# Feed-forward up projections of a fused fp32 block: seven products of quarters in place of eight

## The chip, the cores and the metric

The kernel runs on one core of a Trainium2 chip. The time is the device time of one execution in microseconds, as the median of several; the profile is of one further execution. The metric is that time, lower is better.

## What is computed

The input is x, 2 rows of 2048 tokens with 512 features, in fp32. Four residual steps follow each other; the third is the one that the change touches:

```
x = x + x @ W0[cat] + b0                            # category, per row
x = x + (x @ A[lang]) @ B[lang] + emb[lang]         # low rank, per row
# gated feed-forward, an expert and a shared one, D = 512, FF = 2048
expert_out = (gelu(z @ Wi0[e]) * (z @ Wi1[e])) @ Wo[e]
share_out  = (gelu(z @ sWi0)  * (z @ sWi1))  @ sWo
gate_in = concat(expert_out[:, 0], share_out[:, 0])  # token 0 of the row only
w = softmax(relu(gate_in @ g0) @ g1)
x = x + expert_out * w[0] + share_out * w[1]
# tail: causal averages, gates, soma (gelu), traces, a 512x512 product, layer norm
```

## The kernel before

The tokens are worked through in 4 blocks of 1024 (two for each row of x), each as two halves of 512 tokens. A tensor lies on the chip as 4 tiles of 128 features x 512 tokens for each half. Every fp32 product is made of three matmuls in a rounded format, high x low, low x high and high x high (`three`, L541 to L545), so each operand is kept as a high part and the rest (low part).

For each block TensorE first makes the category and low-rank product (together one matrix) that gives z, then the feed-forward, then the tail. The feed-forward is cut into 8 groups of 512 columns of FF, 4 of the expert and 4 of the shared one. A group has 8 steps (2 halves x 4 tiles of 128 columns). A step is 12 matmuls for the gate tile, 12 for the linear tile and 12 for the down projection of an earlier step, whose four output tiles gather in PSUM banks 0 to 3 over four steps. The gate tiles use PSUM banks 4 and 5, the linear tiles 6 and 7.

Around TensorE:
- ScalarE takes the gelu of the gate tile (L880) and copies the product as the high part `p_hi` (L884).
- VectorE multiplies the linear tile in PSUM by the gelu (`prod`, L1203), subtracts for the low part (`p_lo`, L1207), adds the gathered down tiles into `acc` (L1172), and takes the column of token 0 into `gate_in` (L1178, L1181), which the mixing gate at the end of the feed-forward needs (L1192 to L1198, then matmuls, a softmax, and `w_col`, L1230; from it z2, the sum of both results, is made, L1242).
- GpSimd splits each weight quarter, a high copy (L425) and a subtraction (L429). SyncE loads the weights into `raw_a`, `raw_b` (gate and linear) and `raw_c` (down).

The order of work on each engine is written out in the code; engines wait for each other by counting semaphores. At the end of a block (the seam) the tail of its second half stands beside the category product of the next block: on TensorE `z2_rows(1)`, `out_rows(1)` and then the next block's `category(1)`; on VectorE the four layer norms of the second half (L1333 to L1346). Their results replace what lies in PSUM.

## Time and profile before

| | us |
|---|---|
| median of 3 runs (2756.09 to 2756.8) | 2756.48 |
| the profiled execution's own time | 2757.23 |
| its span on the core | 2755.4 |
| TensorE busy in that span, 11952 matmuls | 2701.0 |
| VectorE, ScalarE and GpSimd busy | 1091.4, 607.7, 1001.9 |

The span runs from the first instruction to the last; the execution's own time has 1.8 us around it. The mean granted clock of TensorE in the span is 0.994 of full speed.

### The profile page before, as it was taken

The page shows a single profiled execution, that of the slowest core. Times are in us where ns is not written, and L with a number is a line of the kernel's source. Part 1 is how long each engine was busy: PE and PEld are TensorE (multiplying, and loading weights), DVE is VectorE, ACT ScalarE, POOL GpSimd, SP SyncE. Part 2 cuts the span into 40 slices and gives each one's busy share as a digit, 9 for nine tenths or more (in the row PEclk, how much of TensorE's full clock was granted, in tenths as well). Part 3 has the DMA queues.
Part 4 walks back from the last instruction along what each step waited for, and adds up shares of the span by engine and source line. Part 5 has one row for each costly group of instructions (what it writes and reads, how often), then busy time and mean ns, then how long its engine had stood idle before and what let it go on. Part 6 is the DMA issues. An engine that isn't in the chain of part 4 may idle for free. (4 is left out here: it accounts for less than half of the span.)

```text
span 2755.4 us, 31480 instructions
## 1 busy us (share of the span) xinstructions
PE 2701.0 (98%) x11952; PEld 2227.1 (81%) x11952; DVE 1091.4 (40%) x1566; ACT 607.7 (22%) x942; POOL 1001.9 (36%) x841
## 2 busy tenths in 40 slices
PE   6999999999999999999999999999999999999998
PEld 5888888887788888888878888888878888888886
DVE  5333222267622222236842223223674222222377
ACT  3111111134311111114331111111442111111142
POOL 4655554400444444440044444442005444444100
PEclk8999999999999999999999999999999999999999
DMA  6323221042311111103231111111322111111220
GB/s 216 108 104 102 103 84 46 0 138 108 107 61 46 46 46 46 46 16 122 107 124 47 46 46 46 46 46 35 137 102 94 47 46 46 46 46 46 62 92 31
DMA packets 112906, 198.23 MB, mean 72 GB/s; under 512 B 7286, under 2 KB 40566, under 8 KB 108470
## 3 DMA queue, kind: packets, MB, share of 16 engines
q1 hardware_dynamic: 112822, 197.11, 20.8%
q8 instruction: 52, 0.85, 0.1%
q14 instruction: 32, 0.26, 0.0%
HBM read 174.03 MB, written 23.07 MB: 72 GB/s over the span
## 5 line engine op out<-in xcount | busy, mean ns | idle before, releaser
L1203 DVE TENSOR_TENSOR prod<-ps,act 128x512 f32<-128x512 f32 x256 | 176.7, 690 | 1092.0 <-PE ps L545 987.3
L543 PE MATMUL ps<-z_hi,w_lo_a 128*128 128x512 f32 x1280 | 500.3, 391 | 9.8 <-DVE z_lo L1312 6.5
L544 PE MATMUL ps<-z_lo,w_hi_a 128*128 128x512 f32 x1280 | 499.0, 390 | 0.0
L545 PE MATMUL ps<-z_hi,w_hi_a 128*128 128x512 f32 x1280 | 498.6, 390 | 0.0
L545 PE MATMUL ps<-z_hi,w_hi_b 128*128 128x512 f32 x1152 | 448.3, 389 | 0.7 <-issue 0.7
L543 PE MATMUL ps<-z_hi,w_lo_b 128*128 128x512 f32 x1152 | 448.6, 389 | 0.0
L544 PE MATMUL ps<-z_lo,w_hi_b 128*128 128x512 f32 x1152 | 448.2, 389 | 0.0
L425 POOL TENSOR_TENSOR w_hi_a<-raw_a,ones_col 128x512 fp32r<-128x512 f32 x128 | 133.3, 1042 | 776.2 <-PE ps L545 763.2
L543 PE MATMUL ps<-p_hi,w_lo_c 128*128 128x512 f32 x1024 | 399.3, 390 | 0.0
L545 PE MATMUL ps<-p_hi,w_hi_c 128*128 128x512 f32 x1024 | 398.5, 389 | 0.0
L544 PE MATMUL ps<-p_lo,w_hi_c 128*128 128x512 f32 x1024 | 398.4, 389 | 0.0
L880 ACT ACTIVATE act<-ps 128x512 f32<-128x512 f32 x256 | 153.2, 598 | 940.7 <-PE ps L545 940.7
L884 ACT ACTIVATE p_hi<-prod 128x512 fp32r<-128x512 f32 x256 | 162.0, 633 | 795.9 <-DVE prod L1203 784.0
L1207 DVE TENSOR_TENSOR p_lo<-prod,p_hi 128x512 fp32r<-128x512 f32 x256 | 244.7, 956 | 205.1 <-ACT p_hi L884 205.1
L473 POOL TENSOR_TENSOR rstd<-mean_var,neg_half 128x1 f32<-128x1 f32 x32 | 17.6, 551 | 759.5 <-DVE mean_var L1338 759.5
L543 PEld LDWEIGHTS ps<-z_hi,w_lo_a 128*128 128x128 f32 x1280 | 240.7, 188 | 64.6 <-DVE z_lo L1312 7.7
L545 PEld LDWEIGHTS ps<-z_hi,w_hi_a 128*128 128x128 f32 x1280 | 240.8, 188 | 50.4
L544 PEld LDWEIGHTS ps<-z_lo,w_hi_a 128*128 128x128 f32 x1280 | 240.8, 188 | 49.7
L545 PEld LDWEIGHTS ps<-z_hi,w_hi_b 128*128 128x128 f32 x1152 | 216.2, 188 | 46.0 <-issue 1.1
L543 PEld LDWEIGHTS ps<-z_hi,w_lo_b 128*128 128x128 f32 x1152 | 216.2, 188 | 44.9
L544 PEld LDWEIGHTS ps<-z_lo,w_hi_b 128*128 128x128 f32 x1152 | 216.2, 188 | 44.7
L1172 DVE TENSOR_TENSOR acc<-ps,acc 128x512 f32<-128x512 f32 x256 | 165.9, 687 | 172.0 <-PE ps L545 172.0
(166 smaller groups left out, 3124.8 us busy)
## 6 DMA issues: line engine op xcount, KB each, us to landing
raw_b<-Wi_in SPq DMA_DIRECT2D x16, 1024.0 KB, 7.3
raw_a<-Wi_in SPq DMA_DIRECT2D x16, 1024.0 KB, 5.1
raw_c<-Wo_in SPq DMA_DIRECT2D x16, 1024.0 KB, 5.4
raw_a<-sWi_in SPq DMA_DIRECT2D x16, 1024.0 KB, 5.0
raw_b<-sWi_in SPq DMA_DIRECT2D x16, 1024.0 KB, 7.2
raw_c<-sWo_in SPq DMA_DIRECT2D x16, 1024.0 KB, 5.3
wide<-xT_in SPq DMA_DIRECT2D x8, 1024.0 KB, 5.7
wide<-g_in SPq DMA_DIRECT2D x4, 2048.0 KB, 9.5
```

The costliest lines, as they stand in the source:

```text
L425: ins = pool.tensor_tensor(part(w_hi, s), part(raw, s), ones, ALU.mult)
L473: pool.tensor_tensor(rstd[:, i % 2, :], mean_var[:, i % 2, 1:2], neg_half[:, :], ALU.pow).then_inc(rstd_ready, 1)
L543: pe.matmul(dst, w[1], v[0], start=first, stop=False)
L544: pe.matmul(dst, w[0], v[1], start=False, stop=False)
L545: return pe.matmul(dst, w[0], v[0], start=False, stop=last)
L880: act.activation(act2[:, s % 2, :], ps[:, H_BANK + s % 2, :], ACT.Gelu_apprx_tanh).then_inc(gelu_ready, 1)
L884: act.activation(p_hi[:, s % 2, :], prod[:, s % 2, :], ACT.Copy).then_inc(p_hi_ready, 1)
L1172: dve.tensor_tensor(dst, ps[:, O_BANK + m, :], src, ALU.add).then_inc(acc_done, 1)
L1203: dve.tensor_tensor(prod[:, s % 2, :], ps[:, L_BANK + s % 2, :], act2[:, s % 2, :], ALU.mult).then_inc(p_ready, 1)
L1207: dve.tensor_tensor(p_lo[:, s % 2, :], prod[:, s % 2, :], p_hi[:, s % 2, :].bitcast(F32), ALU.subtract).then_inc(p_lo_ready, 1)
```

## The change

The up projections of gate and linear are cut in another way. A unit of work, called a quad here, is 256 columns of FF for all 1024 tokens of the block, so a block has 16 quads. The 512 x 256 weight is seen as 2 x 2 quarters (256 features x 128 columns), z as 2 x 2 quarters (256 features x 512 tokens), and the 2 x 2 product is made with seven products of quarters and sums of quarters before and behind (the scheme of Strassen in Winograd's form), in place of eight.

- **TensorE.** In a quad, pass 0 (gate) and pass 1 (linear) of 7 products x 6 matmuls each stand one behind the other, in the banks 5, 6, 7, 4; behind them come both halves of the down projection of the quad before (24 matmuls each, banks 0 to 3). Before, the down matmuls stood between the up matmuls of every step.
- **VectorE.** For each pass 7 sums of a PSUM tile and an SBUF tile, for each quad 4 products gate x linear and 4 subtractions `p_lo`, both now with two inputs in SBUF, 8 additions into `acc`, and the token-0 column.
- **GpSimd.** 4 sums of weight quarters (256 columns each) for each matrix and quad, the low parts of all 7 operands (1792 columns in one operation) and of the down weights (1024 columns). The high copies move to ScalarE (1792 and 1024 columns).
- **ScalarE.** For each pass a copy of the first product out of PSUM (`copy_first`), for each quad 4 gelu, now on SBUF, 4 `p_hi`, and the high copies.
- **Block start.** Sums of z quarters T1 to T4 with their high and low parts (8 sums and 10 low parts on VectorE, `combos`), before the first pass. The category product of the next block's second half stands on TensorE ahead of `z2_rows(1)` and `out_rows(1)`, and the layer norms of the second half on VectorE behind `combos`.
- **Set-up.** The loads of the second row's condition come earlier; the split of the tail's weights for storing goes one part for each quad of the first block.
- Token 0's columns and the first half of the gate's terms are added at each quad and behind quad 13 (`gate_terms(0)`), the rest in the last quad.

```diff
+            def combine(s, blk, q):
+                n = blk * PASSES + 2 * q + s
+                a11, a12, a22, a21, s1, s2, s4 = (raw[s][:, i, :] for i in range(PRODUCTS))
+                pool.wait_ge(raw_loaded[s], blk * (NQ * ONE_DMA) + q * ONE_DMA + ONE_DMA)
+                pool.tensor_tensor(s1, a21, a22, ALU.add).then_inc(combined, 1)
+                pool.tensor_tensor(a21, a11, a21, ALU.subtract).then_inc(combined, 1)
+                pool.wait_ge(combined, n * 4 + 1)
+                pool.tensor_tensor(s2, s1, a11, ALU.subtract).then_inc(combined, 1)
+                pool.wait_ge(combined, n * 4 + 3)
+                pool.tensor_tensor(s4, a12, s2, ALU.subtract).then_inc(combined, 1)
+            def up_rest(s, blk, q):
+                pool.wait_ge(up_hi_ready, blk * PASSES + 2 * q + s + 1)
+                pool.tensor_tensor(flat(w_lo[s])[:, 0:OPERANDS], raw[s][:, :, :].rearrange("p s n -> p (s n)"),
+                                   flat(w_hi[s])[:, 0:OPERANDS].bitcast(F32), ALU.subtract).then_inc(up_split, 1)
+            def down_rest(blk, q, side):
+                pool.wait_ge(down_hi_ready, blk * NQ + q + 1)
+                at = slice(2 * side, 2 * side + 2)
...
+                def quad(q, side):
+                    if not (isinstance(q, int) and q == NQ - 1):
+                        combine(0, blk, q + 1)
+                    down_rest(blk, q, side)
+                    if isinstance(q, int) and q == NQ - 1:
+                        return
+                    up_rest(0, blk, q + 1)
+                    combine(1, blk, q + 1)
+                    if isinstance(blk, int) and blk == 0 and 1 <= q <= 2 * PRE:
+                        part_rest(q - 1)
+                    up_rest(1, blk, q + 1)
...
+            def product(bank, s, operand, b):
+                for k in range(2):
+                    w = (operands(w_hi[s], operand, k), operands(w_lo[s], operand, k))
+                    mm = three(ps[:, bank, :], w, b(k), first=(k == 0), last=(k == 1))
+                mm.then_inc(up_done, 1)
...
+            def up(s, blk, q, first=False):
+                n = blk * PASSES + 2 * q + s
+                pe.wait_ge(up_split, n + 1)
...
+                else:
+                    pe.wait_ge(sum_ready, n * SUMS - 1)
...
+                else:
+                    pe.wait_ge(sum_ready, n * SUMS)
...
+                product(X2, s, S3, lambda k: t_parts(T3, k))
+                product(X3, s, S1, lambda k: t_parts(T1, k))
+                pe.wait_ge(first_copied, n + 1)
...
+            def down(blk, q, h, side, bank_waits, start=True, stop=True, tiles=((0, 0), (0, 1), (0, 2), (0, 3), (1, 0), (1, 1), (1, 2), (1, 3))):
+                for f, m in tiles:
+                    if m == 0:
+                        pe.wait_ge(p_lo_ready, (blk * NQ + q) * 4 + 2 * h + f + 1)
+                    if f == 0 and m == 0:
+                        pe.wait_ge(down_split, blk * NQ + q + 1)
+                    if f == 0:
+                        bank_waits(m)
+                    three(ps[:, O_BANK + m, :], weight(2, 2 * side + f, m), (p_hi[:, 2 * f + h, :], p_lo[:, 2 * f + h, :]),
...
+                def emptied(order):
+                    return lambda m: pe.wait_ge(acc_done, blk * EVACS + order * KT - KT + m + 1)
...
+                def quad(q, side, first=False):
+                    up(0, blk, q)
+                    up(1, blk, q)
+                    down(blk, q - 1, 0, 1 - side, results if first else emptied(2 * q - 2))
+                    down(blk, q - 1, 1, 1 - side, emptied(2 * q - 1))
...
+                def copy_first(s, q):
...
+                    if not (zero and start):
+                        if s:
+                            act.wait_ge(p_ready, (blk * NQ + q) * 4)
+                        else:
...
+                        act.wait_ge(t_lo_ready, blk * 10 + 2)
+                    act.wait_ge(up_done, n * PRODUCTS + 1)
...
+                def sums(s, q):
...
+                    def add(dst, bank, other, product, after=None):
+                        if after is not None:
+                            dve.wait_ge(sum_ready, n * SUMS + after)
+                        dve.wait_ge(up_done, n * PRODUCTS + product)
+                        dve.tensor_tensor(dst, ps[:, bank, :], other, ALU.add).then_inc(sum_ready, 1)
+                    def gated_up(i, order, value, after):
+                        if after is not None:
+                            dve.wait_ge(sum_ready, n * SUMS + after)
+                        dve.wait_ge(gelu_ready, at + order)
+                        dve.tensor_tensor(units[:, i, :], value, units[:, i, :], ALU.mult).then_inc(p_ready, 1)
+                    m1, other = (units[:, 0, :], act2[:, 2, :])[s], act2[:, 3, :]
+                    dve.wait_ge(first_copied, n + 1)
+                    add(u2, X[1], m1, 2)
+                    add(u3, X[2], u2, 3, 1)
+                    add((units[:, 3, :], other)[s], X[3], u3, 4, 2)
+                    if s:
+                        gated_up(3, 1, other, 3)
+                    add(u2, X[3], u2, 4)
+                    add(m1, X[0], m1, 5)
+                    if s:
+                        gated_up(0, 2, m1, 5)
+                    add((units[:, 2, :], u3)[s], X[1], u3, 6)
+                    if s:
+                        gated_up(2, 3, u3, 6)
+                    add((units[:, 1, :], u2)[s], X[2], u2, 7, 4)
+                    if s:
+                        gated_up(1, 4, u2, 7)
...
+                def low(q, order, i):
+                    n = (blk * NQ + q) * 4 + order
+                    dve.wait_ge(p_hi_ready, n)
+                    dve.wait_ge(p_ready, (blk * NQ + q) * 4 + 4)
+                    dve.tensor_tensor(p_lo[:, i, :], units[:, i, :], p_hi[:, i, :].bitcast(F32), ALU.subtract).then_inc(p_lo_ready, 1)
+                def emptied(ffn, out, h, m, first=False):
+                    dve.wait_ge(out_done, blk * (NQ * HV * DOWNS) + out * DOWNS + (KT + m + 1))
+                    dst = tile(acc[:, ffn], m, h)
+                    src = tile(acc[:, 1], m, h) if first else dst
+                    dve.tensor_tensor(dst, ps[:, O_BANK + m, :], src, ALU.add).then_inc(acc_done, 1)
+                def token0(ffn, q, first):
+                    dve.wait_ge(out_done, blk * (NQ * HV * DOWNS) + q * (HV * DOWNS) + DOWNS)
+                    total = gate_in[:, bass.ds(j, 1), ffn * KT:(ffn + 1) * KT].rearrange("p a k -> p (a k)")
+                    if first:
...
+                def quad(ffn, q, first=False, gate=False):
+                    sums(0, q)
+                    sums(1, q)
+                    low(q, 1, 0)
+                    token0(ffn, q - 1, first)
+                    for m in range(KT):
+                        emptied(ffn, 2 * q - 2, 0, m, first and ffn == 0)
+                    low(q, 2, 2)
+                    for m in range(2):
+                        emptied(ffn, 2 * q - 1, 1, m, first and ffn == 0)
+                    low(q, 3, 1)
+                    for m in range(2, KT):
+                        emptied(ffn, 2 * q - 1, 1, m, first and ffn == 0)
+                    low(q, 4, 3)
...
+                if nxt:
+                    x_lo(1, blk + 1)
                 soma_gate(1, 0)
                 for m in range(1, KT):
                     soma_gate(1, m)
                     u_rest(1, m - 1)
                 u_rest(1, KT - 1)
                 if nxt:
-                    x_lo(1, blk + 1)
-                layer_norm(1, 0)
-                if nxt:
-                    z_rest(0, blk + 1)
-                for i in range(1, TT):
+                    z_rest(blk + 1)
+                    combos(blk + 1)
+                for i in range(TT):
                     layer_norm(1, i)

```

On VectorE, in the first feed-forward of before, the rows at the end of the first half of a group, with the wait of each in brackets (`acc` gathers the results, `out_done` counts finished down tiles, the semaphores `h_done`, `l_done` and `up_done` finished up tiles):

```order
L1203 TENSOR_TENSOR prod<-ps,act 128x512 [waits l_done,gelu_ready]
L1207 TENSOR_TENSOR p_lo<-prod,p_hi 128x512 [waits p_hi_ready,out_done]
L1178 COPY gate_in<-ps 128x4 [waits out_done]
L1172 TENSOR_TENSOR acc<-ps,acc 128x512 [waits out_done] x4
L1203 TENSOR_TENSOR prod<-ps,act 128x512 [waits l_done,gelu_ready]
```

In the changed kernel the rows of VectorE behind the last gate x linear product of a quad read:

```order
L1312 TENSOR_TENSOR units<-act,units 128x512 [waits gelu_ready,sum_ready]
L1336 TENSOR_TENSOR p_lo<-units,p_hi 128x512 [waits p_ready,p_hi_ready]
L1350 COPY gate_in<-ps 128x4 [waits out_done]
L1343 TENSOR_TENSOR acc<-ps,acc 128x512 [waits out_done] x4
L1336 TENSOR_TENSOR p_lo<-units,p_hi 128x512 [waits p_ready,p_hi_ready]
L1343 TENSOR_TENSOR acc<-ps,acc 128x512 [waits out_done] x2
L1336 TENSOR_TENSOR p_lo<-units,p_hi 128x512 [waits p_ready,p_hi_ready]
L1343 TENSOR_TENSOR acc<-ps,acc 128x512 [waits out_done] x2
L1336 TENSOR_TENSOR p_lo<-units,p_hi 128x512 [waits p_ready,p_hi_ready]
L1306 TENSOR_TENSOR act<-ps,units 128x512 [waits up_done,first_copied]
L1306 TENSOR_TENSOR act<-ps,act 128x512 [waits up_done,sum_ready]
L1306 TENSOR_TENSOR units<-ps,act 128x512 [waits up_done,sum_ready]
```

The four `p_lo`, which stood one in each step, stand between the additions of the two down halves of the quad before, and the next quad's sums behind them all.

On GpSimd, in the first block of before, the rows that split the weights, a quarter at a time (`quarter` operations are 128x4x128, `raw_a` and `raw_b` gate and linear, `raw_c` down):

```order
L425 TENSOR_TENSOR w_hi_a<-raw_a,ones_col 128x4x128 [waits l_done,h_done]
L425 TENSOR_TENSOR w_hi_b<-raw_b,ones_col 128x4x128
L429 TENSOR_TENSOR w_lo_a<-raw_a,w_hi_a 128x4x128 [waits w_hi_ready]
L429 TENSOR_TENSOR w_lo_b<-raw_b,w_hi_b 128x4x128
L425 TENSOR_TENSOR w_hi_c<-raw_c,ones_col 128x512 [waits out_done,raw_c_loaded]
L429 TENSOR_TENSOR w_lo_c<-raw_c,w_hi_c 128x512 [waits w_hi_ready]
```

In the changed kernel one quad of the first block reads as follows (L443 to L448 are the sums of weight quarters, L453 and L460 the low parts, L465 belongs to the split of the tail's weights):

```order
L443 TENSOR_TENSOR raw_a<-raw_a 128x256 [waits raw_a_loaded]
L444 TENSOR_TENSOR raw_a<-raw_a 128x256
L446 TENSOR_TENSOR raw_a<-raw_a 128x256 [waits combined]
L448 TENSOR_TENSOR raw_a<-raw_a 128x256 [waits combined]
L460 TENSOR_TENSOR w_lo_c<-raw_c,w_hi_c 128x1024 [waits down_hi_ready]
L453 TENSOR_TENSOR w_lo_a<-raw_a,w_hi_a 128x1792 [waits up_hi_ready]
L443 TENSOR_TENSOR raw_b<-raw_b 128x256 [waits raw_b_loaded]
L444 TENSOR_TENSOR raw_b<-raw_b 128x256
L446 TENSOR_TENSOR raw_b<-raw_b 128x256 [waits combined]
L448 TENSOR_TENSOR raw_b<-raw_b 128x256 [waits combined]
L465 TENSOR_TENSOR wide<-wide 128x1024 [waits part_hi]
L453 TENSOR_TENSOR w_lo_b<-raw_b,w_hi_b 128x1792 [waits up_hi_ready]
```

The high copies are gone from GpSimd, and the subtractions are 2 to 3.5 times as wide as before.

On VectorE at the seam of before, the rows from the last tail tile (L1325) to the second layer norm (L1333 is its first row, L1346 its last; L1104 and L1099 are the low parts of x and z of the next block):

```order
L1325 SCALAR_TENSOR_TENSOR c_lo<-acc,c_hi 128x512 [waits u_hi_ready,ln_in_done] x2
L1104 TENSOR_TENSOR z_lo<-wide,z_hi 128x4x512 [waits x_hi_ready]
L1333 BN_STATS stat<-ps 128x6 [waits ln_in_done]
L1336 BN_AGGR mean_var<-stat 128x2 [waits stat_ready,consts_loaded]
L1338 TENSOR_SCALAR mean_var<-mean_var 128x1 [waits mv_ready]
L1339 SCALAR_TENSOR_TENSOR act<-ps,mean_var,gamma 128x512
L1346 SCALAR_TENSOR_TENSOR wide<-act,rstd,ps 128x512 [waits stored_0,scaled_ready,rstd_ready]
L1099 TENSOR_TENSOR z_lo<-acc,z_hi 128x4x512 [waits z_hi_ready]
L1333 BN_STATS stat<-ps 128x6 [waits ln_in_done]
```

In the changed kernel the end of `combos` (L1212 sums, L1222 low parts) and the first layer norm (L1535 on) read:

```order
L1222 TENSOR_TENSOR t_lo<-acc,t_hi 128x512 [waits t_hi_ready]
L1222 TENSOR_TENSOR c_lo<-acc,c_hi 128x512 [waits t_hi_ready] x2
L1222 TENSOR_TENSOR c_lo<-units,c_hi 128x512 [waits t_hi_ready] x2
L1222 TENSOR_TENSOR t_lo<-acc,t_hi 128x512 [waits t_hi_ready]
L1222 TENSOR_TENSOR z_lo<-acc,z_hi 128x512 [waits t_hi_ready] x2
L1535 BN_STATS stat<-ps 128x6 [waits ln_in_done]
L1538 BN_AGGR mean_var<-stat 128x2 [waits stat_ready,consts_loaded]
L1540 TENSOR_SCALAR mean_var<-mean_var 128x1 [waits mv_ready]
L1541 SCALAR_TENSOR_TENSOR act<-ps,mean_var,gamma 128x512
```

All eight sums and ten low parts stand ahead of the first of the four layer norms, where before only one low part of x and, between two norms, one of z stood.

## Rows read from the trace of the kernel before

**Rows 1.** The page: busy us, share of the span, instructions of each engine

```profile
PE 2701.0 (98%) x11952; PEld 2227.1 (81%) x11952; DVE 1091.4 (40%) x1566; ACT 607.7 (22%) x942; POOL 1001.9 (36%) x841
```

**Rows 2.** Stretches: start:end us, busy us (instructions) of five engines, clock, DMA share

```profile
67.19:592.11 524.92, 524.83 (x2323) 433.82 (x2322) 161.26 (x216) 88.44 (x140) 254.61 (x196) 1.00 0.24 81
...
592.11:742.61 150.50, 145.34 (x644) 119.31 (x645) 108.86 (x160) 60.27 (x91) 19.14 (x20) 0.99 0.30 108
...
742.61:1266.95 524.34, 524.34 (x2323) 433.49 (x2321) 154.49 (x216) 88.37 (x140) 219.17 (x181) 1.00 0.16 53
```

**Rows 3.** Timeline of one step: start, length, engine, line, operation [idle before]

```profile
802.45 0.39 PE L543 MATMUL ps<-p_hi,w_lo_c 128*128 128x512 f32 x1
...
802.72 0.69 DVE L1203 TENSOR_TENSOR prod<-ps,act 128x512 f32<-128x512 f32 x1 [5.53 <-PE ps L545]
...
810.61 0.39 PE L543 MATMUL ps<-p_hi,w_lo_c 128*128 128x512 f32 x1
```

**Rows 4.** Groups by line and shape: xcount, busy us, mean ns of one

```profile
L1207 DVE TENSOR_TENSOR p_lo<-prod,p_hi 128x512 fp32r<-128x512 f32 x256 | 244.7, 956 | 205.1 <-ACT p_hi L884 205.1
...
L880 ACT ACTIVATE act<-ps 128x512 f32<-128x512 f32 x256 | 153.2, 598 | 940.7 <-PE ps L545 940.7
...
L884 ACT ACTIVATE p_hi<-prod 128x512 fp32r<-128x512 f32 x256 | 162.0, 633 | 795.9 <-DVE prod L1203 784.0 <-PE ps L545 11.9
...
L832 ACT ACTIVATE z_hi<-acc 128x2048 fp32r<-128x2048 f32 x8 | 15.3, 1916 | 0.4
```

**Rows 5.** GpSimd subtractions by shape: ns shortest/median/longest

```profile
L450 POOL TENSOR_TENSOR c_lo<-trace,c_hi x10: 2391/2399/2717, 86.6 to 356.7; 128x1024 fp32r<-128x1024 f32 x10
...
L429 POOL TENSOR_TENSOR w_lo_b<-raw_b,w_hi_b x128: 1268/1289/1591, 41.8 to 2550.9; 128x512 fp32r<-128x512 f32 x128
```

**Rows 6.** Timeline of VectorE and GpSimd, 160 to 166 us

```profile
161.46 2.40 POOL L450 TENSOR_TENSOR c_lo<-trace,c_hi 128x1024 fp32r<-128x1024 f32 x1
...
161.88 2.53 DVE L1207 TENSOR_TENSOR p_lo<-prod,p_hi 128x512 fp32r<-128x512 f32 x1 [0.83 <-ACT p_hi L884]
```

**Rows 7.** Timeline of VectorE, 845 to 850 us

```profile
846.32 0.16 DVE L1181 TENSOR_TENSOR gate_in<-ps,gate_in 128x4 f32 x1 [0.17 <-PE ps L545]
...
846.43 2.49 DVE L1172 TENSOR_TENSOR acc<-ps,acc 128x512 f32<-128x512 f32 x4
```

**Rows 8.** Timeline where a wait of TensorE ends, 1380 to 1382 us

```profile
1380.55 0.69 DVE L1312 TENSOR_TENSOR z_lo<-wide,z_hi 128x512 fp32r<-128x512 f32 x1 [0.62 <-ACT z_hi L966]
...
1381.29 0.50 PE L543 MATMUL ps<-z_hi,w_lo_a 128*128 128x512 f32 x1 [3.27 <-DVE z_lo L1312]
...
1381.63 0.39 PE L544 MATMUL ps<-z_lo,w_hi_a 128*128 128x512 f32 x1
```

**Rows 9.** The two stretches behind that wait, columns as in group 2

```profile
1381.30:1384.00 2.70, 2.70 (x8) 2.18 (x9) 0.00 (x0) 2.70 (x5) 0.00 (x0) 0.66 0.53 72
...
1384.00:1387.00 3.00, 3.00 (x11) 2.35 (x11) 0.20 (x1) 1.96 (x4) 0.00 (x0) 0.74 1.02 383
```

**Rows 10.** Timeline at the end of the first feed-forward

```profile
585.95 0.38 PE L697 MATMUL ps<-gate_s,ones_row 1*128 1x2 f32 x2
...
588.82 0.15 DVE L1230 COPY w_col<-ps 128x2 f32<-128x2 f32 x1
...
592.11 0.47 PE L543 MATMUL ps<-z_hi,w_lo_a 128*128 128x512 f32 x1
```

**Rows 11.** Timeline of VectorE at the first seam between two blocks

```profile
728.84 0.69 DVE L1333 BATCH_NORM_STATS2 stat<-ps 128x6 f32<-128x512 f32 x1
...
729.91 0.74 DVE L1339 SCALAR_TENSOR_TENSOR act<-ps,mean_var,gamma 128x512 f32<-128x512 f32 x1
...
731.41 0.69 DVE L1333 BATCH_NORM_STATS2 stat<-ps 128x6 f32<-128x512 f32 x1
...
748.32 0.69 DVE L1203 TENSOR_TENSOR prod<-ps,act 128x512 f32<-128x512 f32 x1 [11.14 <-PE ps L545]
```

**Rows 12.** Timeline of ScalarE there, the last category tile

```profile
742.92 0.69 ACT L826 ACTIVATE acc<-ps,c_col 128x512 f32<-128x512 f32 x1 [1.98 <-PE ps L545]
```

More of the change, by code:

```diff
@@ L399, in _ @@
             body(NBLK - 1, False)
+            for i in range(TT):
+                sp.wait_ge(stored[i], NBLK * HV * ONE_DMA)
         @block.gpsimd
@@ L519, in body @@
+                up_rest(1, blk, 0)
+                quad(0, 0)
+                if isinstance(blk, int) and blk == 0:
+                    for q in range(1, NQ - 1):
+                        quad(q, q % 2)
+                else:
+                    with pool.Fori(0, NQ // 2 - 1) as g:
+                        quad(2 * g + 1, 1)
+                        quad(2 * g + 2, 0)
+                quad(NQ - 1, 1)
                 for i in range(TT):
@@ L613, in _ @@
             corrections(1)
-            category(1, 0, lambda m: pe.wait_ge(c_ready, 2), range(3, KT))
+            category(1, 0, lambda m: pe.wait_ge(z_ready, m + 1), range(3, KT))
             pe.wait_ge(m_ready, BATCH * KT)
+            pe.wait_ge(c_ready, BATCH)
             pe.wait_ge(setup_dve, 5)
-            def up_part(s, bank, slot, done):
-                h, f = divmod(s, KT)
-                for k in range(KT):
-                    mm = three(ps[:, bank + s % 2, :], weight(slot, k, f), zed(k, h), first=(k == 0), last=(k == KT - 1))
-                mm.then_inc(done, 1)
@@ L818, in x_hi, with z_tiles @@
                 act.wait_ge(x_loaded[h], blk * ONE_DMA + ONE_DMA)
-                act.activation(half(z_hi, h), xs(h), ACT.Copy).then_inc(x_hi_ready, 1)
-            def z_tiles(h, blk, tiles=range(KT)):
+                act.activation(c_hi[:, :, :] if h and not (isinstance(blk, int) and blk == 0) else half(z_hi, h), xs(h), ACT.Copy).then_inc(x_hi_ready, 1)
+            def z_tiles(h, blk, tiles=range(KT), u_waits=None):
                 row = blk // BPB if isinstance(blk, int) else act.snap(blk // BPB)
@@ L890, in body @@
-                first, last = 0, NG - 1
-                z_tiles(1, blk, range(3 if isinstance(blk, int) and blk == 0 else 2, KT))
-                z_parts(1, blk)
-                for s in range(STEPS):
-                    ffn_step(first, s)
-                with act.Fori(1, last) as g:
-                    for s in range(STEPS):
-                        ffn_step(g, s)
-                for s in range(STEPS):
-                    ffn_step(last, s)
+                downs = blk * (NQ * HV * DOWNS)
@@ new lines, in gate_softmax, with w1_free @@
+                def gate_softmax():
+                    pass
+                def w1_free():
+                    if zero:
+                        act.wait_ge(cat_stored[1], 2 * ONE_DMA)
+                    else:
+                        act.wait_ge(ln_in_done, blk * (HV * TT))
+                up_hi(1, blk, 0, w1_free)
+                quad(0, 0)
+                if zero:
+                    for q in range(1, NQ - 1):
+                        quad(q, q % 2)
+                else:
+                    quad(1, 1)
+                    quad(2, 0)
+                    with act.Fori(1, NQ // 2 - 1) as g:
+                        quad(2 * g + 1, 1)
+                        quad(2 * g + 2, 0)
```

879 lines of the change are left out of this document (460 added, 419 removed).

## Prediction

> **What bounds the kernel now.** The page's first part comes first: TensorE is busy 2701.0 of 2755.4 us, the other engines 22 to 40% [rows 1]. So the time is TensorE's matmuls plus its few holes, and an engine beside it matters only where it makes a hole. The table of stretches says where the work lies: a feed-forward stretch is 524.92 or 524.34 us (the other two 525.33 and 524.46), TensorE busy in all of it at a granted clock of 1.00; between two such stretches lie 150.5 us [rows 2]. The timeline of one step gives the unit: 36 matmuls from 802.45 to 810.61, so 0.2267 us each; and VectorE takes up a tile 0.27 us after the next tile's first matmul has begun [rows 3]. A feed-forward stretch has 8 x 8 x 36 = 2304 such matmuls, 522.3 us: it holds nothing but them.
>
> **What is removed.** For 256 columns of FF the old way needs 96 up and 48 down matmuls, the new one 84 and 48. That is 12 for each quad, 16 x 4 quads: 768 x 0.2267 = 174.1 us of TensorE that bound the time wherever they stood. A quad is then 132 x 0.2267 = 29.9 us: each pass 9.52, each down half 5.44, one product (6 matmuls) 1.36.
>
> **What is added on the other engines.** VectorE's new sums read one PSUM and one SBUF tile, as `prod` did: 0.69, and behind each other 0.60 (4 in 2.49) [rows 3, 7]. ScalarE copies a PSUM tile in 0.60, an SBUF tile in 0.63, and 2048 columns in 1.92, so 1792 in 1.69 [rows 4]. GpSimd subtracts 512 columns in 1.29 and 1024 in 2.40 [rows 5]: on that line 256 take 0.73 and 1792 take 4.06, so a quad is 8 x 0.73 + 2.40 + 2 x 4.06 = 16.4 of its 29.9 us. VectorE has 14 sums and 8 additions (22 x 0.65) and 8 operations with both inputs in SBUF. These are the doubtful ones: a `p_lo` that began beside a GpSimd subtraction of 2.40 (161.46 to 163.86) ended at 164.41, 0.55 after it, and lasted 2.53; over all 256 the mean is 0.96 against about 0.69 alone [rows 4, 6]. So with two SBUF inputs VectorE stands still for what is left of the GpSimd operation. A 4.06 us one can thus cost about 4, and the eight lie between 6 and about 12 us a quad: 20 to 27 of 29.9 in all. No engine is the bound by its sum. What counts is the order in time.
>
> The rule behind this is in the Trainium skill, SBUF — State Buffer, "SBUF: two separate sides" and "Who interferes with whom": a VectorE operation with two SBUF inputs and a GpSimd operation that reads SBUF lock each other out for a whole instruction. The trace agrees (the 2.53 beside the 2.40), and it is the rule that speaks most against this change, which makes these GpSimd operations up to 3.5 times as long; what it would do is rival C.
>
> **A hole in every quad between the two down halves.** Counted from the start of a quad, half 0 of the old quad's down runs from 19.04 to 24.49, into banks 0 to 3, and half 1 wants the same banks at once. VectorE's order puts the token-0 column first, and that waits for all 8 steps of half 0, although bank 0 is complete after 5. So: seen at 24.76; token column 0.11 to the next start [rows 7]; the first addition 0.69, to 25.56; TensorE goes on 0.05 behind it and its first matmul takes 0.11 longer (VectorE ends 1381.24, TensorE 1381.29, next matmul 1381.63) [rows 8]: 25.72. The hole is 1.2 us. The banks behind it come each 0.6, faster than the 0.68 of a tile. In 14 quads a block (in the last the halves are woven otherwise): 17.2 us a block. If the granted clock should fall behind such holes it is dearer: behind a hole of 3.3 us it was 0.66 for 2.70 us and 0.74 for 3.00, which is 1.7 us lost [rows 9]; behind 1.2 us I find no row, and take nothing (rival D).
>
> **The edge in every quad.** The last `p_lo` of a quad falls into the next quad, as it stands behind all additions. GpSimd's 1792-column subtraction for the linear pass (its high copy waits for pass 1 to end) runs from about 27.1 to 31.15, and the second `p_lo`, wanted at 27.4, ends at 31.7; two additions, a `p_lo`, two additions, and the last `p_lo` (each may meet a 0.73 sum) follow, to about 35.5, which is 4.4 after the next quad's start at 31.1. ScalarE's first copy of the next quad overwrites what that `p_lo` reads: it ends at 4.4 + 0.1 + 0.6, and the fifth product wants its bank at 5.44. The slack is 0.1 to 0.3, the doubt of the 4.4 about 0.4 on either side; I put 0.1 a quad on it, 6 us in all.
>
> **Quad 1 of each block** has no such slack, as quad 0 has no down half behind it. There the 4.06 us subtraction begins at 23.3 (counted from quad 0's start) and ends at 27.4; the third `p_lo`, wanted at 23.6, ends at 27.9, the fourth at 28.5, the copy at 29.2; the fifth product wanted it at 24.5. The hole is about 4.9 us.
>
> **The gate.** The four `gate_terms` behind quad 13 are 4 x 0.7 = 2.85 us on VectorE (by the 0.74 of the nearest such operation [rows 11]) in front of the sums of quad 14; its sixth product needs the first of these at 4.4 + 2.85 + 0.75 = 8.0 and would start at 6.8: 1.2 us, 1.3 with the restart. At the end, the chain from the gate's last matmul to the soma product (0.65 to `w_col`, then 588.82 to 592.11, 3.29 [rows 10]) is 3.9 us, with 6 down matmuls beside it now, 1.4 us: 2.4 shows. The relu and the logits between them cost about 0.5. Together 2.9.
>
> **The seam, three times.** Before, the last category tile leaves ScalarE at 743.61, and VectorE is done with the norms and idle for 11.14 us until 748.32 [rows 11, 12]; the feed-forward starts at 742.61 [rows 2]. Now the category stands 48 matmuls (10.9 us) and some transposes earlier, so its last tile comes at about 731. Behind it `combos` still has 11 operations of about 0.7 and waits for ScalarE between: to about 741. Only then come the four layer norms, each 2.57 apart (728.84 to 731.41), and the last needs 1.8 to its scaling (728.84 to 729.91 + 0.74) [rows 11]: 741 + 3 x 2.57 + 1.8 = 750.5. TensorE's first pass waits for all four (they are read from its banks), so it starts near 750.8, 8.2 us later. An idle of that size also costs clock [rows 9], about 2 us, and 1.3 less of low-part work stands after it. I take 9 for each, 27 us.
>
> **The start.** The feed-forward begins at 67.19 [rows 2]. The set-up no longer loads the second row's condition late; against it, the first block's `combos` and ten parts of the tail's split beside GpSimd's work. No row prices this. From −10 to +10; I take −2.
>
> **Sum**, against the profiled execution's own 2757.2: −174.1; a block 17.2 + 4.9 + 1.3 + 2.9 = 26.3, four 105.2; edge 6; seams 27; start −2. 2757.2 − 174.1 + 105.2 + 6 + 27 − 2 = 2719.3. It lies 0.7 above the median of the runs shown, so 2719 stands for the median: 1.4% faster.
>
> **Rivals.** Within 0.2% (5.5 us) is about what a measurement can't tell from no change.
>
> A, the forecast: the holes are there at about these sizes. With the hole between the halves from 1.0 to 1.5, quad 1 from 2 to 6, the seam from 5 to 13, the start from −10 to +10 and the edge from 0 to 0.4 a quad: 2690 to 2750. Chance 0.52.
>
> B: VectorE does not hold TensorE inside the quads, since the banks come free sooner than I count. Then only seams, gate and half of quad 1 are left: 2757 − 174 + 27 + 4 x (4.2 + 2.5) = 2637 with the start at nothing; with 0.15 a quad 2645. Against it: the token column's wait for all 8 tiles, which nothing covers. Chance 0.09.
>
> C, slower: the lock makes the chain of VectorE and ScalarE longer than a quad of TensorE. The place is the last `p_lo` and the first copy behind it, with 0.1 to 0.3 us of slack. When a `p_lo` loses each meeting, or GpSimd loses and slides its 4.06 us subtraction later into the additions, D0, the 4.4 above, moves by 0.73 for each small sum met and by up to 4 for a large one. The gain left is 37 us over 56 quads: beyond 0.66 us more a quad the kernel is slower. With 1.5 more it is 2719 + 84 = 2803; with only 0.75 it is 2761. For it: the 2.53 of [rows 6]; against it: the mean of 0.96 in [rows 4] says most meetings are short. Chance 0.24 (0.06 of it ends within the 0.2%).
>
> D: the granted clock falls behind each hole of 1.2 us, as it did behind 3.3 us [rows 9]. At 1.7 to 2 us each, 56 times, about 2719 + 105 = 2824. Against it: the row behind which the clock fell is of an idle almost three times as long. Chance 0.05. The remaining 0.10 lies between B and A, 2645 to 2690.
>
> The likeliest is A, 2719, with its own range of 2690 to 2750. The range for all cases, 2645 to 2790, leaves out D, the upper third of C and the lower half of B: 0.05 + 0.08 + 0.05. Faster: A 0.51, B 0.09 and the stretch between 0.10, so 0.70; within 0.2%: 0.06 of C and 0.01 of A, 0.07; slower: the rest of C 0.18 and D 0.05, 0.23.
>
> **What would show it.** Matmuls 768 fewer, TensorE busy near 2530. In each quad's timeline an idle of about 1.2 on the first matmul of half 1, released by VectorE's `acc`; about 4.9 on quad 1's fifth product, released by ScalarE's copy; a feed-forward stretch of 16 x 29.9 + 26.3 + 1.5 = 507 against 524 before. At the seam, TensorE idle some 8 us behind VectorE's last layer norm, and a clock under 1 behind it. Wrong would be: holes on other products (sixth, or the first pass), `p_lo` with means far over 1.5 us, or a clock below 0.97 over the feed-forward.

## The result: 0.26% faster, where 1.4% was forecast

The changed kernel takes 2748.73 us (median of 12 runs, 2745.73 to 2751.10) against 2756.36 for the kernel before (12 runs); the ratio is 0.9974, 95% interval 0.9965 to 0.9983. The direction holds and the time lies in the wide range; the size does not hold, 8 us where 37 were forecast. The profiled execution took 2750.94 us with a span of 2749.1, against 2757.23 and 2755.4.

The engines' busy times on the page after, which answer to [rows 1]:

```profile
PE 2570.6 (94%) x11184; PEld 2093.6 (76%) x11184; DVE 2087.9 (76%) x2789; ACT 967.0 (35%) x1304; POOL 1202.5 (44%) x767
```

The 768 matmuls are gone (11952 to 11184), and they are worth 174 us. TensorE's busy time fell by only 130, since it ran more of them at the lower clock (below) and each hole stretches the matmuls at its edges, 0.3 us a quad; and its holes grew from 54 to 178 us. The stretches, as in [rows 2] (first feed-forward, seam, second to fourth feed-forward; the last column but two is the granted clock):

```profile
54.50:583.34 528.84, 494.71 (x2131) 402.21 (x2131) 410.32 (x522) 183.50 (x236) 301.57 (x177) 0.98 0.26 91
583.34:742.25 158.91, 144.99 (x644) 119.21 (x645) 126.47 (x178) 69.63 (x104) 17.88 (x18) 0.97 0.23 88
742.25:1259.39 517.14, 492.03 (x2131) 399.95 (x2131) 387.22 (x505) 166.31 (x215) 272.32 (x167) 0.99 0.17 59
...
1418.84:1938.26 519.42, 494.32 (x2131) 401.59 (x2131) 387.13 (x505) 166.32 (x215) 272.30 (x167) 0.98 0.17 59
...
2097.67:2612.26 514.59, 491.38 (x2131) 400.18 (x2131) 385.50 (x505) 166.62 (x215) 278.49 (x167) 0.99 0.17 59
```

A feed-forward stretch was forecast at 507 and is 515 to 519 in blocks 2 to 4; the first, 529, begins 13 us earlier than before and gives most of that back. The seam is 159 instead of 151, near the forecast. TensorE's waits, grouped by what ended them (total us, times, longest):

```profile
PE ps L523 <- DVE acc L1343: 60.8, 56, 1.7
PE ps L523 <- DVE act L1541: 30.9, 3, 10.4
PE ps L523 <- ACT units L922: 20.8, 4, 5.4
...
PE ps L523 <- ACT act L922: 11.2, 4, 2.9
...
PE ps L523 <- DVE c_lo L1222: 6.0, 1, 6.0
...
PE ps L523 <- DVE act L1306: 2.2, 4, 0.7
```

The first row is the hole between the down halves, 56 times 1.09 us. The second is the seam's layer norms, the third quad 1's fifth product. All three were forecast, near their sizes. The fourth was not: in each block a hole of 2.8 us in quad 14, on the first copy (L922) of pass 1.

**That hole starts in SyncE's queue.** SyncE, GpSimd, ScalarE and TensorE around quad 14 of the first block, from four timelines (start, length, engine, line, operation, and in brackets the idle time before it and what ended it):

```profile
507.65 0.38 SPq L291 DMA_DIRECT2D wide<-g_in  x1
508.08 0.50 SPq L295 DMA_DIRECT2D raw_a<-Wi_in  x1
...
514.38 0.74 POOL L443 TENSOR_TENSOR raw_a<-raw_a 128x256 f32<-128x256 f32 x1 [13.66 <-DMA raw_a<-Wi_in]
...
517.39 1.70 ACT L854 ACTIVATE w_hi_a<-raw_a 128x1792 fp32r<-128x1792 f32 x1 [4.63 <-POOL raw_a L448]
518.99 0.58 ACT L922 ACTIVATE act<-ps 128x512 f32<-128x512 f32 x1
...
519.62 0.80 PE L523 MATMUL ps<-z_hi,w_lo_b 128*128 128x512 f32 x1 [2.87 <-ACT act L922]
```

In the changed code SyncE loads the second half of g0 when the gate's first four terms are done, and the weights of quad 15 stand behind that wait. The terms end at 507.6, so the load is issued at 508.08. GpSimd had then idled 13.66 us; its sums, then ScalarE's high copy, then the first copy behind it in ScalarE's queue are late one after the other.

**The granted clock is the second part.** Quads 2 to 13 of the second block, with a hole of 0.98 to 1.35 us in each, and then stretches behind holes of 9.98 us (seam), 5.42 (quad 1), 2.87 (quad 14) and 0.85 (between the down halves):

```profile
802.54:1178.10 375.56, 362.74 (x1585) 296.35 (x1584) 291.98 (x373) 122.84 (x156) 214.26 (x132) 1.00 0.15 52
...
742.25:745.00 2.75, 2.75 (x7) 2.17 (x8) 0.60 (x1) 0.00 (x0) 2.75 (x1) 0.50 0.25 95
745.00:748.00 3.00, 3.00 (x10) 2.38 (x9) 0.32 (x1) 2.77 (x3) 1.10 (x2) 0.60 0.68 205
775.20:778.00 2.80, 2.80 (x7) 2.22 (x8) 2.49 (x4) 1.26 (x2) 2.72 (x3) 0.50 0.11 42
...
519.60:522.40 2.80, 2.77 (x7) 2.20 (x8) 2.69 (x4) 0.00 (x0) 2.80 (x1) 0.50 0.53 178
522.40:525.40 3.00, 3.00 (x9) 2.32 (x8) 2.97 (x4) 0.00 (x0) 3.00 (x4) 0.50 0.02 9
432.98:438.58 5.60, 5.60 (x24) 4.61 (x25) 5.60 (x4) 2.04 (x2) 4.12 (x2) 1.00 0.01 1
```

At half the clock (0.50 of full speed is the lower level, 1.2 GHz) 2.8 us of matmuls are 1.4 lost. The seam's hole costs 2.6 us beyond its length (2.2 and 2.4 at the other two seams), quad 1's 1.5 (2.7, 2.9 and 1.7 in the other blocks), the one of quad 14 2.9 (1.7, 3.0 and 1.6); the holes of 0.85 to 1.70 us between the halves cost nothing. Summed over stretches of 10 us, TensorE's busy time times (1 − clock) is 12.4 us before and 33.5 after.

### The profile page after: what moved, and what is told of

Read it like the earlier page. It is cut to its first block and busy times, and to the rows that moved or that the text cites. A ratio compares the mean times of both kernels' runs of the same rounds, so it can differ in the third digit from the quotient of the medians.

```text
span 2749.1 us, 33505 instructions
## 1 busy us (share of the span) xinstructions
PE 2570.6 (94%) x11184; PEld 2093.6 (76%) x11184; DVE 2087.9 (76%) x2789; ACT 967.0 (35%) x1304; POOL 1202.5 (44%) x767
## 5 line engine op out<-in xcount | busy, mean ns | idle before, releaser
L1306 DVE TENSOR_TENSOR act<-ps,act 128x512 f32<-128x512 f32 x576 | 389.4, 685 | 242.1 <-ACT act L922 189.0
L523 PE MATMUL ps<-p_hi,w_lo_c 128*128 128x512 f32 x1024 | 406.2, 397 | 60.8 <-DVE acc L1343 60.8
L1336 DVE TENSOR_TENSOR p_lo<-units,p_hi 128x512 fp32r<-128x512 f32 x256 | 401.9, 1572 | 34.6 <-ACT p_hi L957 29.9
L453 POOL TENSOR_TENSOR w_lo_b<-raw_b,w_hi_b 128x1792 fp32r<-128x1792 f32 x64 | 260.5, 4071 | 358.9 <-ACT w_hi_b L854 358.9
L453 POOL TENSOR_TENSOR w_lo_a<-raw_a,w_hi_a 128x1792 fp32r<-128x1792 f32 x64 | 260.8, 4075 | 266.6 <-ACT w_hi_a L854 266.6
L524 PE MATMUL ps<-z_lo,w_hi_a 128*128 128x512 f32 x768 | 303.2, 395 | 0.0
L525 PE MATMUL ps<-z_hi,w_hi_a 128*128 128x512 f32 x768 | 302.8, 394 | 0.0
L1312 DVE TENSOR_TENSOR units<-act,units 128x512 f32<-128x512 f32 x256 | 264.4, 1033 | 26.7 <-DVE act L1306 2.1
L523 PE MATMUL ps<-z_hi,w_lo_b 128*128 128x512 f32 x640 | 251.8, 393 | 11.2 <-ACT act L922 11.2
L524 PE MATMUL ps<-z_lo,w_hi_b 128*128 128x512 f32 x640 | 250.9, 392 | 0.0
L525 PE MATMUL ps<-z_hi,w_hi_b 128*128 128x512 f32 x640 | 250.7, 392 | 0.0
L460 POOL TENSOR_TENSOR w_lo_c<-raw_c,w_hi_c 128x1024 fp32r<-128x1024 f32 x64 | 153.8, 2403 | 121.6 <-ACT w_hi_c L860 121.6
```

The lines of the kernel that those rows point to most:

```text
L453: pool.tensor_tensor(flat(w_lo[s])[:, 0:OPERANDS], raw[s][:, :, :].rearrange("p s n -> p (s n)"), flat(w_hi[s])[:, 0:OPERANDS].bitcast(F32 ...
L460: pool.tensor_tensor(w_lo[2][:, at, :], raw[2][:, :, :], w_hi[2][:, at, :].bitcast(F32), ALU.subtract).then_inc(down_split, 1)
L523: pe.matmul(dst, w[1], v[0], start=first, stop=False)
L524: pe.matmul(dst, w[0], v[1], start=False, stop=False)
L525: return pe.matmul(dst, w[0], v[0], start=False, stop=last)
L1306: dve.tensor_tensor(dst, ps[:, bank, :], other, ALU.add).then_inc(sum_ready, 1)
```

## Experiments

Each starts from the changed kernel (2748.7) and is timed in three rounds unless said otherwise. Times of the kernel before beside them were 2755.0 and 2755.8.

**The load order (e1).**

```diff
                 loads(GATE_AT + 1, shared, QF)
+                loads(GATE_AT + 2, shared, QF)
                 sp.wait_ge(gate_term, blk * 2 * KT + KT)
                 load_g0(1)
-                loads(GATE_AT + 2, shared, QF)
```

> The weights of the last quad are loaded ahead of the wait for the gate's first terms, not behind it; nothing else changes. Theory: in the changed kernel that wait on SyncE's queue held back the load of the gate weights of the last quad, GpSimd and then ScalarE (whose high copy stands ahead of the first copy of pass 1) waited, and TensorE lost 2.7 to 2.9 us and then clock in each block. Then 4 x (2.8 + 0.3 + 1.4 of clock) = 18 us less: about 2731, and only the 0.5 us hole on the sixth product stays in quad 14. Rival, the prediction's own term: the hole comes from the gate's terms in front of the sums on VectorE, and the load is hidden: no change, 2749.

2743.70 us (2740.92 to 2744.95): 5 less, not 18. The hole on the first copy of pass 1 in quad 14 is gone, and another has come. One wait, then VectorE and GpSimd behind quad 13 of the second block, and last the same VectorE row in the changed kernel (first block):

```profile
PE ps L523 <- DVE act L1306: 11.0, 4, 2.8
...
1181.47 4.31 DVE L1375 SCALAR_TENSOR_TENSOR gate_acc<-wide,gate_in,gate_acc 128x512 f32<-128x512 f32 x3
...
1182.79 2.44 POOL L460 TENSOR_TENSOR w_lo_c<-raw_c,w_hi_c 128x1024 fp32r<-128x1024 f32 x1 [2.30 <-ACT w_hi_c L860]
...
505.30 2.33 DVE L1375 SCALAR_TENSOR_TENSOR gate_acc<-wide,gate_in,gate_acc 128x512 f32<-128x512 f32 x3
```

The three `gate_terms` with two SBUF inputs took 2.33 us in the changed kernel, where GpSimd stood idle for want of its weights. With the weights in time its subtraction runs from 1182.79 to 1185.23, the terms end 0.55 behind it, and the sixth product waits 2.7. Theory and rival were each half of it: the queue made one hole, and hid the one that the terms and the lock make.

**The gate's terms in two halves (e5).** As e1, and:

```diff
-                    quad(1, GATE_AT, gate=True)
-                    quad(1, GATE_AT + 1)
+                    quad(1, GATE_AT, gate=(0, 1))
+                    quad(1, GATE_AT + 1, gate=(2, 3))
```

> As e1 (the last quad's weights loaded early), and the gate's four first terms stand two behind quad 13 and two behind quad 14. In e1 the four lasted 4.8 us instead of 2.8, since GpSimd's subtraction of the down weights, no longer late itself, ran beside them, and the sixth product of quad 14 waited 2.8 us. Theory (the lock and the queue together make the price of the gate's terms): two terms of 1.2 to 2.4 us fit under the sixth product's start of 6.8 us in each quad, and the hole and the clock behind it go: 4 x (2.8 + 0.3 + 1.2) = 17 less than e1's 2744, about 2727. Rival: the terms are worth their own length wherever they stand: 2744.

2725.56 us (2724.88 to 2726.13), 18 less than e1 and 23 less than the changed kernel. No wait of TensorE on L1306 or on the copy of pass 1 is left among its waits. So the gate's terms and their load cost 23 us in four blocks, 5.8 each. The traces put all of it in quad 14: the four of them take 149.4 us together in the changed kernel, 141.5 in e1 and 124.6 here.

**The token column by bank (e2).**

```diff
-                    token0(ffn, q - 1, first)
                     for m in range(KT):
+                        token0(ffn, q - 1, first, m)
                         emptied(ffn, 2 * q - 2, 0, m, first and ffn == 0)
```

`token0` then waits for the fifth to eighth step of the half, one for each bank, and adds that bank's column.

> The token-0 column is taken bank by bank, right ahead of each bank's addition, so that the first addition no longer waits for all 8 steps of the half. Theory: the hole of 1.1 us between the halves (1.36 us a quad with its edges) is the whole price, and it goes: 56 x 1.3 = 73 less, about 2676. Rival: the order of the p_lo on VectorE is the next bound at once, since a quad that is 1.3 us shorter puts its end 1.3 us deeper into the next quad, past the fifth product's start: the hole moves there, and the gain is 0 to 30, 2720 to 2749.

2689.91 us (2688.57 to 2692.38), 59 less. Of the 56 holes ten are left:

```profile
PE ps L523 <- DVE acc L1343: 14.6, 10, 1.7
```

The 46 others went and did not come back elsewhere: 59 / 46 = 1.28 each. The rival fell: the hole did not move. In a quad of the second block VectorE and GpSimd show why:

```profile
971.90 0.68 DVE L1336 TENSOR_TENSOR p_lo<-units,p_hi 128x512 fp32r<-128x512 f32 x1
975.18 2.31 DVE L1336 TENSOR_TENSOR p_lo<-units,p_hi 128x512 fp32r<-128x512 f32 x1
...
972.87 4.07 POOL L453 TENSOR_TENSOR w_lo_b<-raw_b,w_hi_b 128x1792 fp32r<-128x1792 f32 x1 [6.56 <-ACT w_hi_b L854]
```

The second `p_lo` now starts 1 us ahead of GpSimd's long subtraction and does not meet it; the third meets it near its end. The mean of all `p_lo` falls from 1.57 to 1.16 us. The ten holes left are quads of the first block, and there the two engines show:

```profile
205.38 2.39 POOL L465 TENSOR_TENSOR wide<-wide 128x1024 f32<-128x1024 f32 x1
...
205.54 2.78 DVE L1312 TENSOR_TENSOR units<-act,units 128x512 f32<-128x512 f32 x1
```

A gate x linear product is held by the split of the tail's weights (it ends 0.55 us behind it), and the first `p_lo`, the token column and the addition come later behind it. That this makes the ten holes is read from the rows here; e8 changes that split.

**GpSimd in pieces (e3).**

```diff
-                pool.tensor_tensor(flat(w_lo[s])[:, 0:OPERANDS], ..., ALU.subtract).then_inc(up_split, 1)
+                for i in range(PRODUCTS):
+                    at = slice(i * PAIR, (i + 1) * PAIR)
+                    ins = pool.tensor_tensor(flat(w_lo[s])[:, at], raw[s][:, i, :], flat(w_hi[s])[:, at].bitcast(F32), ALU.subtract)
+                ins.then_inc(up_split, 1)
```

> GpSimd's subtraction of 1792 columns is made in seven pieces of 256. Theory (the lock): a p_lo then waits for at most one piece, 0.7 us, so the third and fourth p_lo behind quad 0 are no longer late and quad 1's hole of 5.4 us shrinks to about 2.5 with less clock lost behind it; the other quads keep their 1.1 us. Gain 4 x 3.5 = 14, about 2735; the mean p_lo falls from 1.57 to about 1.0 us. Rival: the p_lo wait for the p_hi of ScalarE, not for GpSimd: no gain, or 5 lost to GpSimd's longer total.

2728.97 us (2725.88 to 2730.50), 20 less. The four `p_lo` behind quad 0 of the second block, GpSimd's subtraction beside them and the group of all `p_lo` (xcount, busy us, mean ns), in the changed kernel:

```profile
767.62 6.81 DVE L1336 TENSOR_TENSOR p_lo<-units,p_hi 128x512 fp32r<-128x512 f32 x4
...
768.43 4.32 POOL L453 TENSOR_TENSOR w_lo_b<-raw_b,w_hi_b 128x1792 fp32r<-128x1792 f32 x1 [3.15 <-ACT w_hi_b L854]
...
L1336 DVE TENSOR_TENSOR p_lo<-units,p_hi 128x512 fp32r<-128x512 f32 x256 | 401.9, 1572 | 34.6 <-ACT p_hi L957 29.9
```

and with the pieces, followed by the group of all `p_lo` and TensorE's wait in quad 1:

```profile
761.18 3.58 DVE L1338 TENSOR_TENSOR p_lo<-units,p_hi 128x512 fp32r<-128x512 f32 x4
...
762.08 6.05 POOL L455 TENSOR_TENSOR w_lo_b<-raw_b,w_hi_b 128x256 fp32r<-128x256 f32 x7 [1.81 <-ACT w_hi_b L856]
...
L1338 DVE TENSOR_TENSOR p_lo<-units,p_hi 128x512 fp32r<-128x512 f32 x256 | 224.0, 878 | 37.6 <-ACT p_hi L959 33.5
...
PE ps L525 <- ACT units L924: 10.2, 4, 3.0
```

The four take 3.58 us, not 6.81, though GpSimd needs 6.05 for what took 4.32; the mean `p_lo` is 0.88 us (1.57 before); quad 1's hole is 2.6 on average (5.2 before). By the starts of the quads the four quads 1 are 13 us shorter together, hole and clock, and the four quads 14, whose holes shrink too, 11; 4 come back elsewhere. So the wait was GpSimd's operation, not ScalarE's `p_hi`. That a VectorE operation with two SBUF inputs waits for a whole GpSimd instruction is the rule of the Trainium skill, SBUF — State Buffer, "SBUF: two separate sides". The trace agrees: beside pieces of 0.74 us (median) the mean `p_lo` is 0.88 us, beside operations of 4.06 it was 1.57. The sums with one PSUM input (L1306, L1308 here) lasted 0.67 to 0.69 us in both kernels. That such an operation, with one SBUF input, does not contend with GpSimd stands in the same page of the Trainium skill, "Who interferes with whom"; the trace agrees by those 0.67 to 0.69 us.

**The layer norms by bank (e4).** In the first pass of a block,

```diff
-                        pe.wait_ge(scaled_ready, blk * (HV * TT))
+                        pe.wait_ge(scaled_ready, blk * (HV * TT) - TT + i)
```

with i = 1 to 4 ahead of the first four products (in the code by a helper, `norm(i)`), whose banks hold the four norms' rows in that order.

> The first pass of a block waits for each layer norm's bank apart, not for all four before its first product. Theory: the first three products run under the layer norms, the fourth starts where the first did: 3 x 4 = 12 us less, perhaps 15, about 2735; the clock behind stays low as long as before. Rival: the products fed one each 2.6 us keep the granted clock low for longer, and half of it is given back: about 2743.

2736.90 us (2735.05 to 2740.17), 12 less. The one wait of 10 us for the layer norms became several of 1 to 2 (the line is now L1548), and waits for the sums of the quad behind them (now L1313, 2.2 us in four in the changed kernel) came with them:

```profile
PE ps L523 <- DVE act L1548: 11.9, 10, 2.1
...
PE ps L523 <- DVE act L1313: 8.5, 11, 1.5
```

The rival's clock did not come: at the second seam the granted clock is 1.00 in every stretch of 4 to 5 us from 1398 to 1425, at the first it is 0.60 from 732 to 736 and 1.00 from there, at the third 0.51 from 2080 to 2083.5 and 1.00 from there, where the changed kernel shows 0.50 and 0.60 for 5.75 us behind its one long hole. That the gain is the 12 of the theory is partly luck. From the last quad's start to the next block's the three seams are 20 us shorter together, but the first two quads behind them give 15 of it back, so 5 are left there. Another 5.6 stand in quad 14, which the edit does not touch: its holes of 2.7 to 2.9 us are as long as before, but here only the last of the four has a lower clock behind it. Why the clock spared the others is not shown.

**The hole doubled (e6).** One profile and one time:

```diff
                     low(q, 1, 0)
+                    low(q, 2, 2)
                     token0(ffn, q - 1, first)
                     for m in range(KT):
                         emptied(ffn, 2 * q - 2, 0, m, first and ffn == 0)
-                    low(q, 2, 2)
```

> The second p_lo stands ahead of the token column, so that the hole between the down halves grows from 1.1 to about 2.3 us in 56 quads; everything else as in the changed kernel. Theory (a hole of over 2 us costs clock too, one of 1.1 us does not): each quad is 1.2 longer and loses 1.4 to 1.7 of clock behind it, 56 x 2.7 = 150 more, about 2900, with a granted clock of about 0.5 in the 2.8 us behind the hole. Rival: the clock falls only behind holes of 3 us and more, or not where they stand at equal distances: 56 x 1.2 = 67 more, 2816, at a clock of 1.00.

2874.72 us, 126 more. The first matmul behind one of the holes, and the stretches behind it:

```profile
1027.80 0.50 PE L523 MATMUL ps<-p_hi,w_lo_c 128*128 128x512 f32 x1 [2.19 <-DVE acc L1343]
...
1027.80:1030.60 2.80, 2.80 (x9) 2.20 (x10) 1.74 (x3) 0.14 (x1) 2.58 (x1) 0.67 0.00 0
1030.60:1035.00 4.40, 4.40 (x17) 3.58 (x16) 1.85 (x3) 0.63 (x1) 4.26 (x5) 0.82 0.33 119
1035.00:1054.00 19.00, 19.00 (x85) 15.75 (x84) 11.97 (x18) 6.78 (x9) 8.64 (x5) 1.00 0.13 42
```

The hole is 2.19 us, 1.1 longer, and behind it 2.80 x 0.33 + 4.40 x 0.18 = 1.7 us go by the clock; this quad is 34.0 instead of 31.3. So 1.1 us more of waiting cost 2.7 here. Of the 56 holes, 2.1 to 2.4 us long, 50 have such a stretch behind them and six have none. The longer holes are 63 of the 126 (123.6 in sum, from 60.8); TensorE's busy time grew by 68 (2638.9, from 2570.6), and some other holes shrank. This is rival D's mechanism; in the changed kernel no hole between the halves, 0.85 to 1.70 us, has a lower clock behind it.

**All mends together (e7)**, e2, e3, e4 and e5 in one kernel:

> e2, e3, e4 and e5 together: token column by bank, GpSimd in pieces, layer norms waited for by bank, loads early and gate terms in two halves. If their holes are separate the gains add: 59 (e2) + 20 (e3) + 12 (e4) + 22 (e1 and e5, if e5 is at 2727) = 113 less, about 2636. Rival: with the holes gone VectorE's chain is the bound in the quads, and half of it comes back: 2670 to 2690.

2642.51 us (2639.10 to 2642.76), 106 less than the changed kernel where the single gains add to 59 + 20 + 12 + 23 = 114. VectorE's chain does not become the bound: the rival's 2670 to 2690 did not come.

**The norms woven in, and the first block's split in pieces (e8).** As e7, with the first two layer norms ahead of T3's low parts and the other two ahead of T4's last and z's, and the split of the tail's weights in four pieces of 256 columns:

```diff
                 for j, k in ((T2, 0), (T2, 1), (T3, 0), (T3, 1), (T4, 1)):
+                    if between and (j, k) in ((T3, 0), (T4, 1)):
+                        between((T3, T4).index(j))
                     rest(t_sum(j, k), t_parts(j, k))
...
-                pool.tensor_tensor(part_raw, part_raw, part_hi_out, ALU.subtract).then_inc(part_split, 1)
+                for k in range(2):
+                    for h in range(2):
+                        at = slice(h * PAIR, (h + 1) * PAIR)
+                        ins = pool.tensor_tensor(part_raw[:, k, at], part_raw[:, k, at], part_hi_out[:, k, at], ALU.subtract)
+                ins.then_inc(part_split, 1)
```

> As e7, and the four layer norms at the seam stand between the low parts of combos, each pair ahead of the low parts that only later products need (three low parts, 2 us, move behind the norms); and the split of the tail's weights in the first block is made in four pieces of 256 columns, since it held back VectorE's products there and with them ten of the holes between the down halves (1.15 to 1.7 us in e2). Theory: 3 x 2 + 10 x 1.4 = 20 less than e7, about 2616. Rival: the seam waits for the layer norms themselves, which GpSimd's operations now meet, and the first block's holes come from ScalarE's copy of those weights: within 5 of e7.

2618.01 us (2616.38 to 2623.51), 24.5 less than e7; ratio to the kernel before 0.9506 (0.9490 to 0.9522). Its page and the former 56 holes:

```profile
PE 2537.5 (97%) x11184; PEld 2080.5 (80%) x11184; DVE 1894.0 (72%) x2957; ACT 967.4 (37%) x1304; POOL 1376.1 (53%) x1565
...
PE ps L529 <- DVE acc L1358: 1.7, 6, 0.3
```

It changed two things at once, but the traces of e7 and e8 divide the gain by place: from the first block's start to its last quad 470.7 became 456.7 us (14 less), and from each last quad to the next block 196.9, 195.4 and 195.5 became 193.4, 193.7 and 193.4 (7 less together). The holes of the first block are gone. This is the fastest version made, 5% below the kernel before: 138 of the 174 us that the matmuls are worth are now gained. What is left shows in its waits, quad 1's fifth product (11.0 us in four) and the seam's norms (8.9 in seven) among them.

## Why the prediction was wrong in size, step by step

**Right.** The matmuls removed (768) and their price. The hole in every quad between the halves: 1.23 plus 0.1 for the edge forecast, and twelve quads of the second block take 375.56 us, 31.30 each, 1.37 over their 29.92; the cause (the token column's wait for all 8 steps) is shown by e2 for 46 of the 56. Quad 1's fifth product, forecast 4.9, waits 5.2 on average, its cause (the lock) shown by e3. The seam, forecast at 9 with its clock, is 8.0 longer on average and loses 2.2 to 2.6 in the feed-forward behind it; e4 shows the wait. The edge held: the last `p_lo` ends about 4.2 us into the next quad (806.71 against a start at 802.54), forecast 4.4. Rival B fell, the holes are there. Rival C did not come about, though its lock is real and dear: the mean `p_lo` of 1.57 us is just over the 1.5 that I named as a sign against the forecast, and yet inside the slack. Of the other signs, the clock over the feed-forward is 0.98 to 0.99, above the 0.97 named; TensorE's busy time missed, 2571 in place of 2530.

**The step that failed first: the gate.** Four terms of 0.7 us in front of the sums of quad 14 were to hold its sixth product for "1.2 us, 1.3 with the restart". In the second block quad 14 takes 36.77 us against 31.30 for its neighbours: 5.5, not 1.3 (36.7 to 38.0 in the four blocks). What I priced is the VectorE end of it (0.5 us of hole). What I left out is, first, SyncE's queue: the new load of g0's second half waits for those terms, and the last quad's weights wait behind it. I counted the terms and not what is queued behind those who wait for them. Second, I put no lock on the terms and no clock behind the hole: with the queue mended, in e1, three terms last 4.31 us instead of 2.33, and quad 14 still costs 4.2 more than in e5, not 1.3. By the traces the quads 14 take 19 us more than forecast in the four blocks; by the times of e5 the gate's terms cost 23, 18 more than the 5.2 forecast.

**The second: quad 1 without its clock.** I took 4.9 for the hole and charged no clock, though [rows 9] had a loss of 1.7 us behind a hole of 3.3. Measured behind holes of 4.97 to 5.42 us: 1.5 to 2.9 more, and 0.3 for the matmuls at their edges. Beyond the other hole that every quad has, quad 1 costs 7.8 on average in place of 4.9, 11.5 us in four blocks. For the seam I did charge it, at 2 for 2.4 on average, and at 8.2 + 2 − 1.3 came out 1.4 short, 4 us in three. For the small holes I said that no row prices them and took nothing; that was right for 0.85 to 1.70 us. The trace of the kernel before did have rows on either side: behind holes of 1.52 and 1.67 us (706.35 and 2058.93) the clock is 1.00, behind those of 2.30 (681.17) and 2.24 (2033.65) it is 0.64 and 0.61 for 4 to 5 us, behind another of 2.24 (1356.01) 1.00.

**Smaller, and one the other way:** the gate's end was charged at 2.9 a block on top of the kernel before. The last quad holds 3.8 us beyond its 180 matmuls (40.8), but the stretches of before held 2.0 to 3.0 beyond their 2304 (522.3), which the forecast kept as well: only 1.3 were added, 6 us less in all. (The 507 named for a stretch leaves those 2.5 out; with them the same terms give 509.) The start gains 12.7 us and gives back 9.2 in the first quad (a 6 us wait for `combos`, and clock) and nearly 4 in the quads that follow (the split of the tail's weights on GpSimd), so that nothing is left of the 2 taken for it. The stretch behind the last feed-forward is 1 longer. Together 19 + 11.5 + 4 + 2 + 1 − 6 = 31.5, against the 31.6 between 2719.3 and the profiled 2750.9. So the forecast was helped by luck too: without the gate's end, charged too high, it would have missed by 38.

## What to carry to other kernels

A scheme that saves matmuls on a TensorE-bound kernel pays only as far as the waits it makes are counted, hole by hole; here 174 us were saved and 166 spent, and five edits of order and size gave 106 of them back, two more another 24.5. Follow each added wait into its queue: price not the operation waited for but everything that stands behind the waiting instruction, the next weights' loads above all. Where a VectorE operation reads two SBUF tiles beside a long GpSimd operation, cut the GpSimd operation: slower in sum (6.05 us for 4.32 in e3), it holds VectorE for less at each meeting (0.88 us for 1.57 on average).
